# A two-layer graph attention kernel: one slot's target rows added on VectorE, one of two weighings moved from GpSimd, finish stages joined

**Profiler page.** How to read it: one execution, slowest core, us unless ns; L and a number is a source line. 1 busy time by engine, 2 the same in 40 slices (tenths; PEclk the granted TensorE clock), 3 DMA queues, 4 the chain that set the end, 5 groups by cost and what they waited for, 6 DMA issues and landing times. The chain is left out here.

```text
span 2811.8 us, 31616 instructions
## 1 busy us (share of the span) xinstructions
PE 1982.0 (70%) x7420; PEld 1405.3 (50%) x7420; DVE 1636.0 (58%) x3367; ACT 1052.1 (37%) x2689; POOL 1671.5 (59%) x1709
## 2 busy tenths in 40 slices
PE   1544444455399995669999999953679999999950
PEld 1333333233277773346666666631346666666630
DVE  9311110011066646557787888867468878888866
ACT  0132222222100012345555555533345555555530
POOL 3367666666500021558888888824558888888824
PEclk9767776666699997889999999976889999999975
DMA  3234343334298822334444444520334444444521
GB/s 87 70 103 110 106 105 101 98 105 104 78 268 264 272 88 76 103 82 114 112 115 113 113 113 114 107 54 31 105 84 114 113 113 113 114 112 114 105 87 54
DMA packets 208663, 311.71 MB, mean 111 GB/s; under 512 B 33444, under 2 KB 167590, under 8 KB 208519
## 3 DMA queue, kind: packets, MB, share of 16 engines
q0 software_dynamic: 64512, 171.82, 22.4%
q1 hardware_dynamic: 143847, 138.05, 18.3%
q10 hardware_dynamic: 160, 0.20, 0.0%
HBM read 243.75 MB, written 72.66 MB: 113 GB/s over the span
## 5 line engine op out<-in xcount | busy, mean ns | idle before, releaser
L1035 POOL DMA_INDIRECT gath<-gather_table,SRCI x880 | 842.5, 957 | 259.3 <-issue 234.4
L600 POOL DMA_INDIRECT rows_by_src<-gath,node x440 | 429.6, 976 | 240.3 <-issue 130.3
L571 PE MATMUL p_expd<-X,OHT 128*128 x880 | 305.3, 514 | 313.1 <-ACT gath L584 149.1
L1054 PE MATMUL p_expd<-gath,ident 128*128 128x512 f32 x880 | 423.8, 605 | 85.0 <-DVE work L1112 47.4
L1095 PE MATMUL p_sums<-gath,OH 128*128 128x272 f32 x1760 | 458.8, 405 | 21.0 <-DVE node L1166 19.2
L1058 PE MATMUL p_expd<-node,OHT 128*128 x1760 | 420.5, 382 | 0.0
L571 PEld LDWEIGHTS p_expd<-X,OHT 128*128 128x128 f32 x880 | 221.1, 261 | 394.2 <-issue 352.6
L1058 PEld LDWEIGHTS p_expd<-node,OHT 128*128 128x128 f32 x1760 | 338.7, 192 | 143.6 <-issue 108.2
L1112 DVE SCALAR_TENSOR_TENSOR work<-p_expd,VEC 128x512 f32<-128x512 f32 x440 | 283.0, 685 | 179.4 <-DMA rows_by_src<-gath,node 61.0
L1095 PEld LDWEIGHTS p_sums<-gath,OH 128*128 128x128 f32 x1760 | 327.9, 194 | 93.9 <-issue 23.6
L584 ACT ACTIVATE gath<-p_expd,node 128x256 f32<-128x256 f32 x440 | 171.1, 478 | 487.6 <-remote 358.0
(11 more groups left out here) (242 smaller groups left out, 2153.0 us busy)
## 6 DMA issues: line engine op xcount, KB each, us to landing
gath<-rows_by_src SPq DMA_DIRECT2D x122, 514.0 KB
LBC<-local_rows SPq DMA_DIRECT2D x330, 128.0 KB
gath<-gather_table,SRCI POOLq DMA_INDIRECT x880
rows_by_src<-gath,node POOLq DMA_INDIRECT x440
gather_table<-gath SPq DMA_DIRECT2D x50, 132.0 KB
node<-gather_table SPq DMA_DIRECT2D x10, 640.0 KB
x<-X SPq DMA_DIRECT2D x5, 640.0 KB
gath<-x SPq DMA_DIRECT2D x1, 3200.0 KB
```

Of the source, the lines that this page charges most:

```text
L571: ins = pe.matmul(expd[q % 2][:, g // 2, (g % 2) * D:(g % 2 + 1) * D], OHT[:, q % 2, g * P:(g + 1) * P], Xv[:, bass.ds(tiles[g // 2], 1), ...
L600: pool.indirect_dma_start(sup_d[:, :], bass.IndirectOffsetOnAxis(POSI[:, i:i + 1], 0), U[:, q % 4, g, :], None, bounds_check=EP - 1, oob_i ...
L1035: pool.indirect_dma_start(ROWS[:, i % (RING * G), 0:XW], None, tab_d[:, :], bass.IndirectOffsetOnAxis(SRCI[:, i:i + 1], 0)).then_inc(gathe ...
L1054: pe.matmul(expd[q % 2][:, k, :].rearrange("p (g n) -> p g n", g=2), ident[:, :], slots(q, 2 * k, 2 * k + 2)[:, :, 0:D], start=True, stop= ...
```

**Starting point.**

- median of 3 runs: 2809.85 us (2805.32 to 2814.59)
- profiled execution: 2813.64 us, span 2811.8 us
- busy share of the span: PE 70%, weight loads 50%, DVE 58%, ACT 37%, POOL 59%
- granted TensorE clock, mean: 0.866 of full speed

**Reference program.**

```python
def _gatv2_layer(x, src, dst, Wl, Wr, att, b):       # N 3125 nodes, D 256, H 8 heads of C 32
    xl = (x @ Wl).reshape(n, H, C)
    xr = (x @ Wr).reshape(n, H, C)
    e = jax.nn.leaky_relu(xl[src] + xr[dst], 0.2)
    score = jnp.einsum('ehc,hc->eh', e, att)
    smax = jax.ops.segment_max(score, dst, num_segments=n)
    ex = jnp.exp(score - smax[dst])
    denom = jax.ops.segment_sum(ex, dst, num_segments=n)
    alpha = ex / jnp.maximum(denom[dst], 1e-16)
    out = jax.ops.segment_sum(alpha[:, :, None] * xl[src], dst, num_segments=n)
    return out.reshape(n, H * C) + b
...
# 50000 edges sorted by dst, and a loop edge for each node
x = _layernorm(x + graph_convolution(x))
y = x
for Wl, Wr, att, b in two_layers:
    y = y + gelu(_gatv2_layer(y, src, dst, Wl, Wr, att, b))
x = _layernorm(x + y)
```

**Patch.**

- The identity matmul and the one-hot matmul add gathered and target rows for slots 0 to 2 of a group; for slot 3 TensorE makes the target rows alone and VectorE adds the gathered rows. VectorE's product is then three calls (two slots, one, one).
- GpSimd weighs slot 0 only, VectorE slots 1 to 3, and GpSimd issues one more group of gathers ahead of its first weighing.
- On TensorE the sums of a step come ahead of the carried lines of the chunk; the two sums of a group are signalled one by one. The last, shorter chunk goes through the chain two steps earlier.
- The next layer's weights are loaded during the edge stage. The finish of the first layer and the second layer's projection are one stage, and so are the finish of the second layer and the layer norm, both without GpSimd in the merge and piece by piece (five pieces of five tiles). The partial score comes from TensorE, by weights made from Wl and att.

The diff, cut to its core:

```diff
-                def chunk_at(t, lag):
-                    u = (t - lag) // WG
-                    return u if (t - lag) % WG == 0 and 0 <= u < NW else None
+                def chunk_at(t, past):
+
+                    for u in range(NW):
+                        if WG * u + groups(u) - 1 + past == t:
+                            return u
+                    return None
...
-                        for q in range(NG + RING - 2):
-                            a = q - RING + 2
+                        for q in range(NG + RING - 1):
+                            a = q - RING + 1
                             if a >= 0:
                                 pool.wait_ge(exps, 2 * (a // WG) + 2)
-                                weigh(pool, a, 0, 2, slots(a, 0, 2)[:, :, D:XW]).then_inc(by_pool, 1)
+                                weigh(pool, a, 0, 1, slots(a, 0, 1)[:, :, D:XW]).then_inc(by_pool, 1)
...
-                            for k in range(2):
-                                pe.matmul(expd[q % 2][:, k, :].rearrange("p (g n) -> p g n", g=2), ident[:, :], slots(q, 2 * k, 2 * k + 2)[:, :, 0:D],
+                            pe.matmul(expd[q % 2][:, 0, :].rearrange("p (g n) -> p g n", g=2), ident[:, :], slots(q, 0, 2)[:, :, 0:D],
                                           start=True, stop=False)
+                            pe.matmul(expd[q % 2][:, 1, 0:D], ident[:, :], slots(q, 2, 3)[:, 0, 0:D], start=True, stop=False)
                             pe.wait_ge(hot_t, q + 1)
                             for g in range(G):
                                 ins = pe.matmul(expd[q % 2][:, g // 2, (g % 2) * D:(g % 2 + 1) * D], OHT[:, q % 2, g * P:(g + 1) * P],
-                                                TARGET[:, bass.ds(tiles[g // 2], 1), :], start=False, stop=(g % 2 == 1))
+                                                TARGET[:, bass.ds(tiles[g // 2], 1), :], start=(g == 3), stop=(g >= 1))
...
-                                pe.wait_ge(added, 2 * a)
-                                for g in range(G):
-                                    ins = pe.matmul(sums[g // 2][:, 0:RW], OH[:, a % 2, g, :], slots(a, g, g + 1)[:, 0, :], start=(g % 2 == 0), stop=(g % 2 == 1))
+                                for k in range(2):
+                                    if a:
+                                        pe.wait_ge(added, 2 * a - 1 + k)
+                                    for g in (2 * k, 2 * k + 1):
+                                        ins = pe.matmul(sums[k][:, 0:RW], OH[:, a % 2, g, :], slots(a, g, g + 1)[:, 0, :], start=(g % 2 == 0), stop=(g % 2 == 1))
...
+                            if u is not None:
+                                pe.wait_ge(copied, u + 1)
+                                pe.transpose(CARRIED[:, 0:1], ENDS[:, 0:P], ident[0:1, 0:1])
...
-                            for k in range(2):
-                                ins = dve.scalar_tensor_tensor(Tv[:, q % 2, 2 * k:2 * k + 2, :, 0:C].rearrange("p g h c -> p g h c"),
-                                                               expd[q % 2][:, k, :].rearrange("p (g h c) -> p g h c", g=2, h=H), 0.0,
-                                                               VEC[:, 2, :].rearrange("p (h c) -> p h c", h=H).unsqueeze(1).broadcast_to([P, 2, H, C]),
-                                                               ALU.max, ALU.mult)
-                            ins.then_inc(weighted, 1)
+                            zs = work[:, q % 2 * D:q % 2 * D + D]
+                            dve.tensor_tensor(zs, expd[q % 2][:, 1, D:], slots(q, 3, 4)[:, 0, 0:D], ALU.add).then_inc(z_ready, 1)
+                            dve.scalar_tensor_tensor(Tv[:, q % 2, 0:2, :, 0:C], expd[q % 2][:, 0, :].rearrange("p (g h c) -> p g h c", g=2, h=H), 0.0,
+                                                     ATT.unsqueeze(1).broadcast_to([P, 2, H, C]), ALU.max, ALU.mult)
+                            dve.scalar_tensor_tensor(Tv[:, q % 2, 2, :, 0:C], expd[q % 2][:, 1, 0:D].rearrange("p (h c) -> p h c", h=H), 0.0,
+                                                     ATT, ALU.max, ALU.mult)
+                            dve.wait_ge(z_ready, q + 1)
+                            dve.scalar_tensor_tensor(Tv[:, q % 2, 3, :, 0:C], zs.rearrange("p (h c) -> p h c", h=H), 0.0,
+                                                     ATT, ALU.max, ALU.mult).then_inc(weighted, 1)
...
+                                weigh(dve, a, 1, G, slots(a, 1, G)[:, :, D:XW] if last else EXPS[:, G * (a % WG) + 1:G * (a % WG) + G, :]).then_inc(by_dve, 1)
...
+                def merge(dve, link, k, part):
+
+                    Y = XL[:, piece(k)]
+                    A = ACC[:, piece(k), 0:D]
+                    if part == 0:
+                        link(dve.tensor_tensor(split(A), split(A), by_head(EDGE[:, piece(k)]), ALU.mult))
+                    if part == 1:
+                        dve.wait_ge(rows_in[k], 16)
+                        link(dve.tensor_tensor(split(Y), split(Y), by_head(SHARE[:, piece(k)]), ALU.mult))
+                    if part == 2:
+                        link(dve.tensor_tensor(Y, Y, A, ALU.add))
+                    if part == 3:
+                        dve.tensor_tensor(Y, Y, VEC[:, 0, :].unsqueeze(1).broadcast_to([P, EACH, D]), ALU.add).then_inc(gelu_in, 1)
...
+                            for t in range(NT):
+                                k, i = t // EACH, t % EACH
...
+                                if k + 1 < PIECES:
+                                    for p in {0: (0,), 1: (1, 2), 2: (3,)}.get(i, ()):
+                                        merge(dve, link, k + 1, p)
+                                    if i == 3:
+                                        residual(k + 1)
...
+                                pe.matmul(psum_x[t % 4][:, 0:D], ident[:, :], Xv[:, t, :], start=True, stop=False)
+                                pe.matmul(psum_x[t % 4][:, 0:D], ident[:, :], X1[:, t, :], start=False, stop=False)
+                                pe.wait_ge(gelu_ready, t // EACH + 1)
+                                pe.matmul(psum_x[t % 4][:, 0:D], ident[:, :], XL[:, t, :], start=False, stop=True).then_inc(joined, 1)
...
+                            for k in range(PIECES):
+                                for p in range(4):
+                                    merge(dve, link, k, p)
+                                if k >= 2:
+                                    scale(k - 2)
+                                if k:
+                                    moments_of(k - 1)
```

More of the change, by code:

```diff
@@ L807, in _ @@
                     layernorm(dve, moments, rooted, chain, 2 * NT, normed)
[L810 to L847, removed]
-                            if past(t, 4):
[L849 to L863, removed]
-                            if past(t, 2):
[L865 to L886, removed]
-                            if past(t, 2):
-                                pe.wait_ge(evacuated, t - 1)
-                            for k in range(2):
[L890 to L898, removed]
-                            for k in range(2):
[L900 to L934, removed]
-                            if now:
-                                dve.wait_ge(lin_ready, t + 1)
-                                dve.tensor_reduce(LR[:, s, 0, D:D + H], LIN.rearrange("p (h c) -> p h c", c=C), AX, ALU.add).then_inc(linear, 1)
-                                dve.wait_ge(z_ready, t + 1)
-                                dve.scalar_tensor_tensor(ZR[:, s % 2, :], ZR[:, s % 2, :], 0.0, VEC[:, 2, :], ALU.max, ALU.mult).then_inc(relu_ready, 1)
-                            if prev:
-                                dve.wait_ge(sums_ready, t)
-                                dve.tensor_tensor(OWN[:, bass.ds(t - 1, 1), :], S8.unsqueeze(1), LR[:, o, 0, D:D + H].unsqueeze(1), ALU.add).then_inc(self_ready, 1)
-                        lagged(dve, one, 1)
@@ new lines, in build, with part, _, one @@
+        Wl, Wr, att = gat[0][0:3]
+        ctx, sem, ps = stage()
+        with ctx:
+            psum_t = [ps(f"t{k}", [P, 512]) for k in range(2)]
+            psum_o = [ps(f"o{k}", [P, 512]) for k in range(2)]
+            w_in, copied, transposed, evacuated, product, att_ready, rows_copied = (
+                sem("w_in"), sem("copied"), sem("transposed"), sem("evacuated"), sem("product"), sem("att_ready"), sem("rows_copied"))
+            lin_ready, z_ready, sums_ready, linear, relu_ready, self_ready = (
+                sem("lin_ready"), sem("z_ready"), sem("sums_ready"), sem("linear"), sem("relu_ready"), sem("self_ready"))
+            rows_stored = [sem(f"rows_stored{k}") for k in range(4)]
+            def part(at, n):
+                return gath[:, 12 * D + at:12 * D + at + n]
+            LR = part(0, 8 * XW).rearrange("p (s k w) -> p s k w", s=4, k=2)
+            LIN = part(8 * XW, D)
+            ZR = part(8 * XW + D, 2 * D).rearrange("p (s w) -> p s w", s=2)
+            S8 = part(8 * XW + 3 * D, H)
+            with nc.Block() as block:
```

(118 more changed lines are left out.)

346 lines of the change are left out of this document (240 added, 106 removed).

**Effect.** Change in run time: +4.9%.

The kernel became slower: 2945.07 us (median of 9 runs, 2929.26 to 2969.31) against 2811.39 us for the kernel before on the same chip (10 runs). The ratio is 1.0486, 95% interval 1.0453 to 1.0519. The profiled execution took 2937.59 us, its span is 2935.7 us, 123.9 us longer than that of before.

What follows compares the result with a forecast made beforehand. The prediction took VectorE, at 6.0 to 6.1 us a group, to replace GpSimd as the limit. Groups cost 20 us; finish, between layers and last chunks save 15, 12 and 6: -13, so 2798 us, range 2760 to 2845.

Steps and rivals of the forecast that it cites:

- Its own terms: Whole kernel: 20 us lost in the groups, 15, 12 and 6 us gained elsewhere, -13 us in sum.
- its rival with a group of 6.25 us: Edge stage: VectorE's added calls don't overlap and wait for TensorE in chunks; 2835 us; slower by over 0.3% given 0.35.
- the pace passes from GpSimd to VectorE and the groups gain nothing: Steady edge-stage groups: GpSimd loses about 0.5 of 5.98 us, VectorE needs 6.0, 6.1 with short waits, and sets the pace.
- The increment: VectorE's added work per edge-stage group: net 0.45 us for an addition and second product call, 0.27 us for a third slot.
- The level: VectorE's total time per steady edge-stage group: estimated 5.3 us before the change and 6.0 us after.
- 20 us for the groups: Steady edge-stage groups: 0.1 us more each over about 100 groups in each of two layers costs some 20 us.
- Putting the sums ahead of the carried lines gives TensorE slack that is no longer asked for: TensorE's order in the edge stage: the new order gives slack that is no longer needed; no separate size given.
- The finish, predicted at 15 us less after the last layer and 12 us less between the layers: Finish stages: no GpSimd and piecewise work save about 15 us last; projection starting before the merge completes saves about 12.
- The costs named: Finish after the last layer: GpSimd's residual additions cost 15.6 us; VectorE's 1280-element addition takes 3907 ns beside GpSimd.
- The shorter last chunk, 3 us a layer,: Last chunk of each layer's edge stage: being shorter, it may save 3 us a layer.

**Why the prediction was wrong.**

The prediction was 2798 us in a range of 2760 to 2845; the kernel took 2945.07 against 2811.39 us before. Its own terms, 13 us less than the 2809.85 us before, give 2797 us, and its rival with a group of 6.25 us gives about 2831 and not 2835; nothing hangs on either.

**The main cause.** Before, GpSimd's loop of four gathers and a weighing of two slots took 5.98 us and spaced the groups evenly; TensorE ran 628 us of each edge stage at an unbroken full clock. With one slot to weigh, the loop takes 5.56 us and no longer spaces anything: GpSimd runs ahead until the ring is full. TensorE's results then often came late, and in 26 of the 46 chunks counted (four groups each) its clock fell to the 1.2 GHz level, for 177 us in all, so that a group took 6.69 and 6.48 us instead of 5.97. Nearly all of the loss lies in those chunks: one with a fall took 27.96 us and one without 24.25, against 23.89 before. Two runs show that the cause is GpSimd's loop: with two slots weighed by GpSimd again, and everything else of the change kept, the kernel took 2829.73 us (ratio 1.0011, 0.9994 to 1.0028); with the change whole and GpSimd merely slowed by an unread product of 0.41 us a group, its loop was 6.02 us, the clock 1.00, and the kernel took 2834.44 us (1.0061, 1.0037 to 1.0084). Putting back another part of the change alone returned less than half of the loss. How a quicker GpSimd makes TensorE's results late is not shown.

**The step that failed: "the pace passes from GpSimd to VectorE and the groups gain nothing".** It put the pace that GpSimd had given at nothing, and took the next fullest engine to be the next limit, at its sum of busy times. The increment was right: VectorE's busy time rose from 325.96/67 = 4.87 to 325.92/59 = 5.52 us a group, by 0.65 where 0.72 was estimated, with the added calls at 420, 415 and 448 ns and the weighing at 946. The level was not: the estimate for before, 5.3 us, came from the top of the page's eights, and 6.0 was forecast for after. And VectorE did not set the pace: with its third slot's weighing left out and GpSimd as light as after, the kernel was still at 2916.06 us (1.0349). In the trace the pace falls to the loop between TensorE and VectorE around the chunk's scans. In the chunk that was followed, VectorE waits 2.16 us for a transpose that is signalled late, the addition behind the scans comes late, TensorE waits 2.23 us for it, and its next matmuls run at half rate (four in 2.18 us instead of 1.15). The prediction allowed 20 us for the groups; they lost 117.

**The rival in the prediction** had the side right: a group of 6.25 us, 2835 us in all, if VectorE's calls did not overlap and waited for TensorE in the chunks. The waits in the chunks happened; the added calls did overlap, each starting before the one ahead of it had ended (the addition of 0.42 us is followed after 0.33). The rival had no term for TensorE's clock or its late signals, and came out 110 us short.

**How much of it is the clock.** 177 us at half rate can cost at most 89 of the 113 us that those 46 chunks lost, if TensorE was busy throughout. With 256 identity columns a group given back to TensorE, the time at 0.5 fell to 44 us, 22 us at most, but the same chunks still lost 66 us: the kernel took 2902.17 us (1.0279) and 90 of 343 signals were late. So the recorded clock does not account for the loss by itself. Nor do the columns alone keep the clock: with all four slots' rows on TensorE and VectorE's products as before, which has the same columns, it was at 0.5 for 177 us and the kernel took 2969.30 us (1.0485). A standstill of TensorE in nearly every chunk was there before too, at an unbroken full clock, from 1400 to 1800 us:

```profile
PE p_turned L1080 <- ACT line L1240: 26.4, 16, 2.0
```

That is 26.4 us in 16 waits, 1.65 us each, the longest 2.0. The Trainium skill, "TensorE: Matmul & The Clock Gate", section "HAM oscillation — how this bites in real kernels", tells of a matmul kernel whose waits between pieces throttle TensorE anew in every piece. This trace agrees in kind: the clock record falls to 0.5 in 26 of 46 chunks, in the one followed beside a standstill of 2.23 us. There the waits were for DMA; here that one is for VectorE.

**"Putting the sums ahead of the carried lines gives TensorE slack that is no longer asked for"** did not hold, for the order mattered. With the old order back and the rest of the change kept the kernel took 2915.41 us (1.0319), so a third of the loss went with the new order, but only while GpSimd was light; with two slots weighed by GpSimd again the new order stayed and nothing was lost.

**The finish, predicted at 15 us less after the last layer and 12 us less between the layers, gained nothing:** 89.9 to 91.0 us and 115.4 to 118.5 us. The costs named were saved: GpSimd's additions of 15.6 us are gone and VectorE's of 1280 elements fell from 3907 to 1492 ns, 5 × 2.4 = 12 us. But the pieces do not overlap. In the last stage VectorE stands 6.53 us for the root in three of the five pieces, 19.6 us, because ScalarE takes it only behind the next piece's gelu and evictions, and then behind the load of its function table (1.28 us). Between the layers TensorE starts earlier (it waited 56.7 us for its first input before, 17.9 us now) and then waits about 6.7 us for each of the next four pieces. What was summed was work removed; what was needed was the new chain of a piece.

**The shorter last chunk, 3 us a layer,** fits: with two slots weighed by GpSimd again a group took 6.004 instead of 5.974 us, about 3 us more over 100 groups, yet the first edge stage took 726.0 against 725.5 us, so about 2.5 us were saved elsewhere in it. That is an inference, not a run of its own, and the further group of gathers that GpSimd now issues ahead could have saved them as well.

**Left open:** what first delays TensorE's signals. They come late while the clock record still says full speed, so the record of the clock does not show the beginning: of the 108 late signals 68 fall in the 8 us ahead of a recorded fall, and 2 in a stretch recorded at 0.5. Slowing VectorE instead of GpSimd, by a product of 256 elements a step, left only 14 us at 0.5 and 23 of 376 signals late, but VectorE was then busy 93 to 95% and probably itself the limit, and the kernel took 2891.24 us (1.0267). That fits the view that steady spacing is what counts, whichever engine gives it; it doesn't prove it.

**What to carry to other kernels.**

The fullest or steadiest engine may be the one that spaces the others; before relieving it, ask what sets the pace next, and whether the engines that are left wait for each other in a ring (here transpose, scan, addition, sums). The cheapest test of such a change is to slow the relieved engine alone by an unread operation: if the time returns, its spacing was worth more than its work. For a stage that is cut into pieces, add up the chain of one piece over all its engines, not the work that leaves.

**What the runs showed of the hardware that was not expected.**

- A kernel can get faster by more work on one engine: 0.41 us a group of unread products on GpSimd took it from 1.0486 to 1.0061 of the time before.
- TensorE's semaphore events came more than 0.3 us after the modelled end of its matmuls in 108 of 426 signals that could be timed in the kernel after (one transpose by 2.57 us), in none of 342 before, and in none of 398 with GpSimd slowed. Most did so where the granted clock is recorded as 1.0. The Trainium skill, "TensorE: Matmul & The Clock Gate", section "Seeing it yourself", warns that the clock's trace events on this chip have been seen to be unreliable. These rows are in keeping with that, but no run here tells a late clock record from another delay.
- VectorE's addition of 128x1280 elements in the finish took 1.49 us after the change, with no GpSimd operation beside it, and 3.5 to 4.2 us before, with GpSimd's additions beside it; the statistics of 256 elements, which also had GpSimd beside them before, took 414 ns then and 415 now.
